# The last mixture of a two-layer attention and mixture kernel: seven of its eight experts computed on scattered slots instead of on all tokens

**Profiler page.** How to read it: one execution, slowest core, us unless ns; L and a number is a source line. 1 busy time by engine, 2 the same in 40 slices (tenths; PEclk the granted TensorE clock), 3 DMA queues, 4 the chain that set the end, 5 groups by cost and what they waited for, 6 DMA issues and landing times.

```text
span 335.0 us, 5707 instructions
## 1 busy us (share of the span) xinstructions
PE 285.9 (85%) x2004; PEld 192.8 (58%) x2004; DVE 243.4 (73%) x578; ACT 193.7 (58%) x353; POOL 117.2 (35%) x143
## 2 busy tenths in 40 slices
PE   1996847199999998746999999999989999999994
PEld 0575523158887876621344555456657777777772
DVE  2567798387886445649877877646798799899777
ACT  1364241035555554323478668868777888888871
POOL 6874273875544400231533110101026335225000
PEclk9999698589999999965599999999999999999998
DMA  7926384267987795763260000400001110000002
GB/s 204 315 89 245 83 174 84 33 44 114 221 161 144 170 186 115 172 174 80 81 172 7 3 1 3 130 1 0 2 0 63 65 64 0 3 0 0 2 0 64
DMA packets 17745, 29.04 MB, mean 87 GB/s; under 512 B 2652, under 2 KB 10228, under 8 KB 17461
## 3 DMA queue, kind: packets, MB, share of 16 engines
q1 hardware_dynamic: 15411, 25.47, 27.7%
q0 software_dynamic: 1024, 2.10, 8.1%
q10 hardware_dynamic: 1282, 1.12, 1.3%
HBM read 21.14 MB, written 5.24 MB: 79 GB/s over the span
## 4 chain that ended last, share of the span: by engine, by line
PE 59%; DVE 15%; issue 11%; ACT 5%; DMA 4%; POOL 4%; ACTq 0%; DVEq 0%; POOLq 0%
PE bank L785 55%; POOL xg L534 3%; DVE score L1619 2%; DMA packc<-in_packc 2%; DMA big<-q_parts 1%; DMA xg<-normalised,slot_token 1%; DVE xn L1284 1%; POOL rstd L484 1%; PE bank L1116 1%; ACT frbuf L775 1%; ACT pbuf L779 1%; DMA q_parts<-parts 1%; ACT gT L691 1%; DVE pbuf L1406 1%; PE bank L979 1%
## 5 line engine op out<-in xcount | busy, mean ns | idle before, releaser
L785 PE MATMUL bank<-frbuf,splits 128*128 128x512 f32 x384 | 95.9, 399 | 1.3 <-DVE frbuf L1665 0.9
L785 PEld LDWEIGHTS bank<-frbuf,splits 128*128 128x128 f32 x384 | 69.7, 188 | 21.5 <-issue 5.3
L1665 DVE TENSOR_TENSOR frbuf<-pbuf,frbuf 128x512 fp32r<-128x512 f32 x64 | 52.5, 830 | 11.9 <-ACT pbuf L779 11.5
L775 ACT ACTIVATE frbuf<-bank,biases 128x512 fp32r<-128x512 f32 x64 | 44.2, 691 | 13.2 <-PE bank L785 9.8
L1619 DVE TENSOR_REDUCE score<-bank 128x2 f32<-128x512 f32 x64 | 42.2, 687 | 13.3 <-PE bank L785 12.4
L751 ACT ACTIVATE pbuf<-bank 128x512 f32<-128x512 f32 x64 | 37.1, 598 | 15.9 <-PE bank L785 15.6
L534 POOL DMA_INDIRECT xg<-normalised,slot_token x32 | 36.2, 1131 | 27.1 <-PE bank L931 14.0
L779 ACT ACTIVATE pbuf<-bank,biases 128x512 f32<-128x512 f32 x64 | 43.8, 684 | 0.0
L785 PE MATMUL bank<-ks,big 128*128 128x256 bf16 x128 | 29.6, 324 | 5.2 <-DVE score L1619 3.7
L484 POOL TENSOR_TENSOR rstd<-veps,mhalf 128x4 f32<-128x4 f32 (+1 forms) x10 | 9.4, 941 | 61.6 <-DVE veps L1276 59.5
L564 POOL CAST splits<-ew 128x512 fp32r<-128x512 f32 x16 | 13.1, 819 | 45.8 <-PE bank L785 45.8
(11 more groups left out here) (195 smaller groups left out, 479.5 us busy)
## 6 DMA issues: line engine op xcount, KB each, us to landing
big<-in_w SPq DMA_DIRECT2D x8, 704.0 KB, 7.6
ew<-in_ew SPq DMA_DIRECT2D x16, 256.0 KB, 3.4
big<-in_w SPq DMA_DIRECT2D x8, 384.0 KB, 9.1
ks<-k_parts SPq DMA_DIRECT2D x2, 1024.0 KB, 10.3
big<-ks SPq DMA_DIRECT2D x8, 256.0 KB, 5.3
big<-q_parts SPq DMA_DIRECT2D x8, 256.0 KB, 3.9
k_parts<-parts SPq DMA_DIRECT2D x2, 768.0 KB, 4.6
q_parts<-parts SPq DMA_DIRECT2D x8, 192.0 KB, 2.4
```

Source lines behind the costliest of these rows:

```text
L775: a.activation(acth[:, n % NA, :], bank[n % 3][:, :], ACT.Gelu, bias=bias).then_inc(f_hi, 1)
L785: return pe.matmul(out_, lhsT, rhs, start=start, stop=stop, skip_group_check=True)
L1665: v.tensor_tensor(out=actl[:, n % NA, :], in0=act[:, n % 4, :], in1=acth[:, n % NA, :].bitcast(F32), op=ALU.subtract).then_inc(f_lo, 1)
```

**Starting point.**

| what | value |
|---|---|
| time, median of 3 | 336.58 us |
| span of the profiled execution | 335.0 us |
| TensorE busy | 285.9 us (85%), 2004 matmuls |
| VectorE busy | 243.4 us (73%) |
| ScalarE busy | 193.7 us (58%) |
| GpSimd busy | 117.2 us (35%) |
| share of the chain that ended last | TensorE 59%, VectorE 15%, issue 11%, ScalarE 5%, DMA 4%, GpSimd 4% |

**Computes.**

```python
    def _moe(x, Wr, W1, b1, W2, b2):              # T = 1024, D = 128, E = 8, F = 512, TOPK = 2
        capacity = max(1, int(T * CAPACITY_FACTOR / E))                     # 160
        xt = x.reshape(T, D)
        probs_full = jax.nn.softmax(xt @ Wr, axis=-1)
        topv, topi = jax.lax.top_k(probs_full, TOPK)
        topv = topv / jnp.sum(topv, axis=-1, keepdims=True)
        onehot = jax.nn.one_hot(topi, E, dtype=x.dtype)
        rank = jnp.cumsum(onehot, axis=0)
        keep = (rank <= capacity).astype(x.dtype) * onehot
        w = jnp.einsum('tk,tke->te', topv, keep)
        h = jax.nn.gelu(jnp.einsum('td,edf->etf', xt, W1) + b1[:, None, :], approximate=False)
        y = jnp.einsum('etf,efd->etd', h, W2) + b2[:, None, :]
        return jnp.einsum('te,etd->td', w, y)
    ...
    x = x + _L0_xattn_ref(_layernorm(x), ctx_768, ...)
    x = x + _L0_ffn_ref(_layernorm(x), ...)
    x = x + _L1_xattn_ref(_layernorm(x), ctx_768, ...)
    x = x + _moe(_layernorm(x), Wr, W1, b1, W2, b2)
```

**Change tried.** One expert (number 0) is still computed for all tokens, in plain fp32 matmuls, with its outputs laid out by tokens and added to x with the router's weight as a scalar per row. The other seven work on 320 slots each. The router runs in three passes (chunks 0 to 3, 4 to 5, 6 to 7) and needs no softmax: the two weights come from a power of e. GpSimd scatters each chunk's normalised rows, with weights and token number, twice to a table in device memory, at rows that the ranks give. The queue of SyncE reads the table back by expert; TensorE transposes the rows and computes both layers in plain fp32. The weighted outputs of the first five of them are scattered to two planes in device memory (first and second choice), which are read back and added to x by GpSimd; those of the last two are combined by one-hot matmuls. The expert weights now all lie in the chip's memory before the stage. The table and planes are blanked by DMAs during the attention.

```diff
+PASSES = (range(0, 4), range(4, 6), range(6, 8))
-QS = [(0, 0), (1, 0), (0, 1), (1, 1)] + [(e, h2) for e in range(2, 8) for h2 in range(2)]
+ND = 1
+QS = [(e, h2) for h2 in range(2) for e in range(ND)]
+NT = len(QS) * NF
+SPARSE = range(ND, E1)
+NSP, NCB = len(SPARSE), 2
+NSC = NSP - NCB
+CAPE = 2 * CAP1
...
# SyncE's queue
-            for e in range(RING1, E1):
-                sp.wait_ge(f_w2, e - RING1 + 1)
+            for e in range(2, E1):
+                sp.wait_ge(a_ST, NH * (e // 2))
                 expert_weights(e)
+            sp.wait_ge(sc_out, 16 * 2 * NC)
+            sp.wait_ge(a_ST, NB * NH)
+            slot_rows_in(0, 1, rows_in[0])
+            slot_rows_in(1, NSP - 1, rows_in[1])
+            sp.wait_ge(pl_out, 48 * NSC)
+            sp.wait_ge(x3_sb, NC)
+            for i, plane in enumerate((plane0, plane1)):
+                sp.dma_start(plane, planes[i * T:(i + 1) * T, :].rearrange(
+                    "(c p) d -> p c d", p=P)).then_inc(pl_in, 16)
...
# GpSimd
+            def scatter_rows(p, chunks):
+                pool.wait_ge(r_slot, p + 1)
+                pool.wait_ge(r_w, p + 1)
+                pool.wait_ge(ln_out, 8 + p + 1)
+                for c in chunks:
+                    for k in range(2):
+                        pool.indirect_dma_start(
+                            out=slot_rows, out_offset=bass.IndirectOffsetOnAxis(
+                                ap=slot_of[:, c, k:k + 1], axis=0),
+                            in_=xn[:, c, :], in_offset=None).then_inc(sc_out, 16)
+            def scatter_outputs(i):
+                pool.wait_ge(s_meta, 1 if i == 0 else 2)
+                pool.wait_ge(s_y, i + 1)
+                for b in range(3):
+                    pool.indirect_dma_start(
+                        out=planes, out_offset=bass.IndirectOffsetOnAxis(
+                            ap=row_of[lanes(b), i, b:b + 1], axis=0),
+                        in_=ysc[lanes(b), i, b, :], in_offset=None).then_inc(pl_out, 16)
...
-            for e in range(2, E1):
-                for i in range(2):
-                    split_weights(e, i)
+            router_power(0)
+            pool.wait_ge(t_init, 16 * 8)
+            scatter_rows(0, [0])
+            power(9)
+            scatter_rows(0, [1, 2])
+            router_power(1)
+            scatter_rows(0, [3])
+            power(10)
+            scatter_rows(1, PASSES[1])
+            router_power(2)
+            scatter_rows(2, PASSES[2])
+            for i in range(NSC):
+                scatter_outputs(i)
+            pool.wait_ge(pl_in, 32)
+            pool.wait_ge(f_sum, len(QS))
+            pool.tensor_tensor(out=x[:, :, :], in0=x[:, :, :], in1=plane0, op=ALU.add
+                               ).then_inc(x_pl, 1)
+            pool.wait_ge(x_pl, 1)
+            pool.tensor_tensor(out=x[:, :, :], in0=x[:, :, :], in1=plane1, op=ALU.add
+                               ).then_inc(x_pl, 1)
...
# TensorE
-                mm(o, wh, xTh[:, half(h2)], stop=False)
-                mm(o, wh, xTl[:, half(h2)], start=False, stop=False)
-                mm(o, wl, xTh[:, half(h2)], start=False).then_inc(f_H, 1)
+                mm(bank[HIDDEN_BANK[n % 2]][:, :], expert(e)[0][:, chunk(f)], xnT[:, half(h2)]
+                   ).then_inc(f_H, 1)
...
+            def slot_hidden(i, f):
...
+                mm(bank[SPARSE_BANK[m % 3]][:, 0:CAPE], expert(e)[0][:, chunk(f)], xs[:, i % 2, :]
+                   ).then_inc(s_H, 1)
+            def slot_outputs(i):
+                pe.wait_ge(s_act, NF * (i + 1))
...
+                for b in range(3):
+                    for f in range(NF):
+                        ins = mm(bank[3 + i % 2][lanes(b), chunk(b)], hid[:, i % 2, f, slots(b)],
+                                 expert(SPARSE[i])[1][:, f, :], start=(f == 0), stop=(f == NF - 1))
+                ins.then_inc(s_Y, 1)
...
+            ffn_hidden(0)
+            for kc in range(2):
+                head_values(4 * NB - 1, kc)
+            router_ranks(1)
+            output_transposes(6)
+            output_transposes(7)
+            ffn_hidden(1)
+            normed_transposes(6)
+            normed_transposes(7)
+            ffn_hidden(2)
+            attention_out(6)
+            attention_out(7)
+            ffn_hidden(3)
+            norm_transposes(10)
+            ffn_out(0, (0, 1))
+            router_logits(2)
+            ffn_out(0, (2, 3))
+            ffn_hidden(4)
+            router_ranks(2)
+            for n in range(5, NT):
+                ffn_hidden(n)
+            ffn_out(1, range(4))
+            for h2 in range(2):
+                weights_transposes(h2)
+            for h2 in range(2):
+                bias_sums(h2)
+            slot_transposes(0)
+            for i in range(NSP):
+                for f in range(NF):
+                    slot_hidden(i, f)
+                if i + 1 < NSP:
+                    slot_transposes(i + 1)
+                if i > NSC:
+                    combine1(i - 1 - NSC)
+                slot_outputs(i)
+            combine1(NCB - 1)
```

More of the change, by code:

```diff
@@ L209, in build @@
         qf, oun, onrm, onT = qbuf, qbuf, vbuf, kbuf
[L212 to L218, removed]
@@ new lines, in _ @@
+            a.activation(zero[:, 0:1], zero[:, 0:1], ACT.Gelu).then_inc(a_step, 1)
+            a.wait_ge(a_O, 4 * NB)
+            a.copy(oun[:, half(1)], bank[6][:, :]).then_inc(a_oun, 1)
+            gelu(0)
+            normed_copy(6)
+            normed_copy(7)
+            gelu(1)
+            gelu(2)
+            gelu(3)
+            norm_transposed(10)
+            for n in range(4, NT):
+                gelu(n)
+            for h2 in range(2):
+                weights_transposed(h2)
+            slot_features(0)
@@ new lines, in ffn_out, with weights_transposes @@
+            def ffn_out(q, chunks):
+                e = QS[q][0]
+                pe.wait_ge(f_act, NF * (q + 1))
+                if q == 1:
+                    pe.wait_ge(x3_sb, NC)
+                for c in chunks:
+                    for f in range(NF):
+                        ins = mm(bank[3 + q][:, chunk(c)], act[:, NF * q + f, chunk(c)],
+                                 expert(e)[1][:, f, :], start=(f == 0), stop=(f == NF - 1))
+                    ins.then_inc(f_Y, 1)
+            def weights_transposes(h2):
+                pe.wait_ge(r_wp, len(PASSES))
+                pe.wait_ge(x3_sb, NC)
+                for c in range(4):
+                    ins = pe.transpose(bank[5 + h2][0:E1, chunk(c)], wtok[:, 4 * h2 + c, :],
+                                       ident[:, :])
+                ins.then_inc(r_wTp, 1)
@@ new lines, in bias_sums, with slot_transposes @@
+            def bias_sums(h2):
+                pe.wait_ge(r_wT, 2)
+                pe.wait_ge(ld_small, 80)
+                mm(bank[6 + h2][:, :], b2[:, :], wT[0:E1, half(h2)], stop=False)
+            def slot_transposes(i):
+                pe.wait_ge(rows_in[0 if i == 0 else 1], 64)
+                if i == 0:
+                    pe.wait_ge(r_wT, 1)
+                else:
+                    pe.wait_ge(s_x, i)
+                for b in range(3):
+                    n = lanes(b).stop
+                    ins = pe.transpose(bank[5][:, slots(b)], rows[lanes(b), i, b, 0:P],
+                                       ident[0:n, 0:n])
+                ins.then_inc(s_xp, 1)
@@ new lines, in combine1 @@
+            def combine1(j):
+                for h2 in range(2):
+                    for b in range(3):
+                        pe.wait_ge(s_yl, 3 * j + b + 1)
+                        pe.wait_ge(s_PT, 3 * j + b + 1)
+                        for y in (ych, ycl):
+                            ins = mm(bank[6 + h2][:, :], y[lanes(b), j, b, :],
+                                     PT[j][lanes(b), b, half(h2)], start=False,
+                                     stop=(j == NCB - 1 and b == 2 and y is ycl))
+                    if j == NCB - 1:
+                        ins.then_inc(s_sum, 1)
@@ new lines, in dense_sum @@
+            def dense_sum(q):
+                e, h2 = QS[q]
+                v.wait_ge(r_wp, len(PASSES))
+                v.wait_ge(f_Y, 4 * (q + 1))
+                if q:
+                    v.wait_ge(f_sum, q)
+                for i in range(4):
+                    c = 4 * h2 + i
+                    ins = v.scalar_tensor_tensor(
+                        out=x[:, c, :], in0=bank[3 + q][:, chunk(i)],
+                        scalar=wtok[:, c, e:e + 1], in1=x[:, c, :], op0=ALU.mult, op1=ALU.add)
+                ins.then_inc(f_sum, 1)
@@ new lines, in _ @@
+            normalise(10)
+            router_choices(2)
+            router_pair(2)
+            router_slots(2)
+            router_weights(2)
+            for q in range(len(QS)):
+                dense_sum(q)
+            slot_choices(0, 1, 0)
+            slot_choices(1, NSP - 1, 1)
+            ahead = [(j, b) for j in range(NCB) for b in range(3)]
+            for i in range(NSC):
```

(5 more changed lines are left out.)

691 lines of the change are left out of this document (376 added, 315 removed).

**Outcome.** New time over old: 0.945, so faster.

The changed kernel took 320.8 us (median of 4, 317.4 to 324.5) against 338.4 us for the kernel before (median of 4, 335.7 to 341.5). The ratio is 0.945, 95% interval 0.940 to 0.950; it compares only the faster executions of each kernel, since both kernels also have slower ones at a lower clock. The forecast was 295 us, 285 to 307: the direction held and the size did not. The gain on the medians is 17.6 us where the forecast had 41.6.

A forecast was written before the change was run, and what follows sets the result against it. TensorE was to set the last stage's pace: attention to 213.5 us, sparse part from 243.5, about 41 to its end, 4 for sum, store and issue (288.5), 5 for low clock: span 293.5, time 295 us, range 285 to 307.

The forecast's parts named there:

- the hand-over: Between attention and sparse part: outputs, normalisation, router, four last scatters and row reads; sparse part begins at about 243.5 us.
- the end of the attention: Before the router's last chunks: the attention was to end near 213.5 us.
- the price of a plain fp32 product: In the sparse experts on TensorE: 0.39 us for 320 columns, 0.16 for 128; seven experts with combination 37 us.
- 5 us of low clock: TensorE idles some 6 us while the rows travel, then runs at 1.2 GHz; 5 us charged.
- The planes: At the end: last scatter lands (5 us), planes return (5), two GpSimd adds of 2.5 us; about 41 us after sparse start.
- The strongest way to the other side: Clock low through the whole sparse part (+37 us), scatters and planes waiting on each other (+8): about 340 us; slower at 0.01.

**Why the forecast had the direction and missed the size.**

The change made the kernel faster because TensorE, which sets the last stage, has less to do there: before, 64 tiles of six fp32r matmuls of 512 columns took about 96 us of it; after, seven experts on 320 slots took about 6.04 us each, with the dense expert (some 16 us) under the hand-over. From the last attention maximum to the end the kernel took 128.0 us before and 103.9 after. That the last stage is bound by TensorE was right, before and after (41.02 us busy of 42 at full clock in the sparse part).

The forecast of the span was 293.5 us, the traced span 316.7. Two of its steps failed: the end of the attention, put 22.3 us too early, and the price of a plain fp32 product, which made the sparse part 14.4 us longer than forecast. The 23.2 us between the spans, step by step:

**The cost of a plain fp32 product was mis-sized: +14.4 us in the sparse part.** The forecast took 0.39 us for 320 columns and 0.16 us for 128, and so 37 us for the seven experts with their combination. It read a group's busy sum divided by its count as one product, but a plain fp32 product stands as two matmul instructions in the trace, and the row that it took for 128 columns was that of transposes, which are one. Measured: 0.60 us and 0.26 us, and 51.4 us from the first expert's transposes (259.5 us) to those of the end (310.9). The experts, 6.04 us each instead of 4.4, make 11.5 of the 14.4 us; the combination took 7.3 us instead of 6, and most of the rest are three waits of 0.6, 0.7 and 0.9 us. With each product made one instruction, by bf16 operands and the identity in place of the weights, the six experts behind the first and the combination took 29.6 us instead of 47.1, and the kernel 311.1 us. Counting the products in the code against the instructions in the row would have shown it: the row had 16 for 8. The Trainium skill (FP8 and Floating Point Precision, TensorE Precision Notes) puts true fp32 at four passes through the array. The trace agrees: 512 columns cost 1.00 us a product (3.01 us for three), four times the 0.25 us of one fp32r matmul (95.9 us for 384). So the three fp32r parts of before, 0.75 us, were cheaper per column on TensorE than the plain product, and the whole gain comes from computing 320 of 1024 rows.

**The end of the attention was put too early: +22.3 us.** The forecast had it at 213.5 us; the last output products ended at 235.8. Three things are in that:

- 10.6 us are a misreading of the kernel before, whose own last output products ended at 224.1 us. They were interleaved with the first expert tiles; an earlier group of the same products ends at 213.5, which is where the forecast put the end.
- 5.9 us were added by the change behind the last maximum (23.1 us instead of 17.1). TensorE stood still for 3.25 us in front of a transposition (1.3 us of it because the normalisation's power waited behind scatters on GpSimd), the clock then fell, and a dense hidden tile stood ahead of the last head values. With the power taken ahead of those scatters the outputs ended 2.8 us earlier; with the wait filled by idle products 1.5 us earlier and at full clock. Neither brought the last slots forward by more than 0.4 us, mainly because the clock fell later instead: 16 dense output products ahead of the router's last pass took 3.46 and 3.21 us, where they take 1.95.
- 5.8 us lie ahead of that. The maxima of the attention scores took 58.0 us instead of 56.6. TensorE waited 1.2 us for rows that stood in the queue behind blanking transfers, a wait that the kernel before does not have; with twice as many blanking transfers the wait was 2.5 us and the maxima took 60.8 us. Traces with unchanged blanking reach from 57.4 to 59.4, so that size is uncertain. The other 4.4 us were a later start, in stages that the change does not edit, where the clock was 0.50 from 60 to 80 us instead of 0.75. Of the 15 traces with the changed stage five began at 150.1 to 152.2 us with the clock near 0.75 there, and ten at 154.3 to 156.9 with it near 0.50; the two traces of the kernel before both began near 150.5. That the change has no part in this is argued from the traces of its variants, not shown.

**The hand-over was over-charged: -6.3 us.** The forecast had 30 us from the attention's last outputs to the start of the sparse part, through residual, normalisation, router, scatters and reads; to the first expert's transposes it took 23.7 us. It was also seen too simply, as a chain that ends with the rows. The first expert's transposes waited for nothing but TensorE's own dense work, and TensorE waited 0.7 us for the rows of the other six. So it is a near tie of GpSimd's 16 scatters (1.27 us each), with the reads behind them, and TensorE's dense work. Without the dense expert the last slots came 0.7 us earlier; with half the scatters 1.2 us; with GpSimd's and TensorE's order changed 2.6 us, of which 1.6 us reached the end.

**The clock was charged where this execution did not pay it: -5 us.** The forecast charged 5 us of low clock at the start of the sparse part. In the profiled execution the clock was 1.00 there, with TensorE busy 4.22 and 4.30 us of 5 just before; it fell at the attention's end instead (0.66 from 230 to 235 us), which is part of the 5.9 us above. That is luck in part: in the second trace of the same kernel it was 0.78 and 0.54 from 260 to 270 us, and the first expert's hidden matmuls took 4.61 us instead of 2.39, so 2.2 us of the charge were paid. With the dense expert left out it was 0.50 from 245 to 260 us, as the forecast had feared, and the kernel was no faster (320.0 us). The Trainium skill (TensorE: Matmul & The Clock Gate, Part 1) says that how many matmuls run at the low clock varies from run to run of the same kernel; the two traces of the changed kernel agree, with 0.66 in one and 0.50 in the other from 230 to 235 us, and 3.9 us between their last slots.

**The planes were over-charged: -2.2 us.** The forecast let the planes in device memory, which carry five experts' outputs, end the kernel, 8 us behind TensorE's part. They kept pace: without them the end moved by 0.8 us, and from TensorE's last combination to the end it took 5.8 us. They would have been last only with cheaper products, as the run with one instruction a product showed.

The five add up to 22.3 + 14.4 - 6.3 - 5.0 - 2.2 = 23.2 us. So the direction was forecast by the right mechanism, and the size would have been missed by more but for the 13.5 us that the last three steps had charged too much. The strongest way to the other side, a low clock through the whole sparse part, did not happen.

**What to carry to other kernels.**

Before dividing a group's busy sum by its count, count the operations in the code: plain fp32 products stood as two instructions each and transposes as one, and a price taken without that was 35 to 40% low. Price a routed part by rows times passes, since fewer rows in a dearer format gave back much here (0.31 of the rows at 1.33 times the cost). A small operation that a critical engine needs must not queue behind scatters on GpSimd, nor a small transfer behind bulk ones; and when two engines end a hand-over together, moving one alone shows almost nothing, so change both. Last, a wait that is filled or shortened is not yet a gain: look at the granted clock of the stretches behind it, since here the low clock moved there and took the gain back.

**What the runs showed of the hardware.**

The cost of one short idle stretch was larger than the stretch. After 3.25 us of waiting (1.54 us busy of 5) TensorE's clock fell to 1.2 GHz for a part of the next 5 us in one execution and for the next 10 us in another, and the last slots came 3.9 us later in the second. Idle products in the wait kept it at 2.4 GHz, but in several versions with a filled or shortened wait it fell later instead, between 235 and 270 us. Each of the 15 traces with the changed stage has a low stretch somewhere between 225 and 270 us. Where it lay in the first sparse expert, eight fp32 matmuls of 320 columns took up to 4.61 us instead of 2.39. So single traces of the same kernel differ by more than most of the edits here: from the last maximum to the end 103.9 and 110.0 us.

An indirect scatter of 128 rows of 528 bytes kept GpSimd for 0.96 us, and in a row of them the next began 0.30 us later; the last landed 2.4 us after it was issued.
